# Column-half weight loads in order of use, first statistics held back, and spaced loads of the third and fourth tile, in a fused attention and expert kernel on eight cores

## The diff under test

Each weight matrix is laid out by column halves on the host, so that a half is one contiguous row of a partition. The order of the opening loads is changed. The statistics rows and the masks wait for the first tile. The column means are taken by quarters of 256 columns. The memsets go from GpSimd to VectorE. In each later set of four tiles, the loads of the third and fourth wait until the first and second have had their first key group projected. The order of the opening's projections in `reckon()` and its estimated durations are changed accordingly; the whole static order follows from them. The list `STATS` is written otherwise, its first 16 entries are the same.

```diff
-OPENING = [("WL", 0, 0), ("XL", 0), ("WL", 2, 0), ("XQ", 0), ("WL", 1, 0), ("XL", 1), ("XL", 2), ("XL", 3), ("WL", 0, 1), ("WL", 2, 1),
-           ("LL",), ("WL", 1, 1)]
+OPENING = [("WL", 0, 0), ("XL", 0), ("WL", 1, 0), ("XL", 1), ("WL", 0, 1), ("WL", 2, 0), ("XQ", 0), ("WL", 1, 1),
+           ("XL", 2), ("XL", 3), ("WL", 2, 1), ("LL",)]
...
# reckon()
-        put(("XL", a), "POOL", 1100, (done("KP", a - NXB, 3, 1), 200), (done("VP", a - NXB, 3, 1), 200), (OPENING[-1], 0))
-        put(("load", "XL", a), "DMA", 7000, (("XL", a), 1000))
+        put(("XL", a), "POOL", 1100, (done("KP", a - NXB, 3, 1), 200), (done("VP", a - NXB, 3, 1), 200), (OPENING[-1], 0), *([(done("KP", a - 2, 0, 1), 200)] if a % NXB > 1 else []))
+        put(("load", "XL", a), "DMA", 6500, (("XL", a), 1000))
...
-        for w in (0, 2, 1):
-            fill("CM", (w, hf), 8 * MM, ("CE", w, hf), "DVE", 4450, (("load", "WL", w, hf), 2000))
+        for w in (0, 1, 2):
+            for n in (2 * hf, 2 * hf + 1):
+                fill("CM", (w, n), 4 * MM, ("CE", w, n), "DVE", 2300, (("load", "WL", w, hf), 2000))
...
-    rq(0)
-    rb(0), rb(1)
-    kq(0, 0)
-    qq(0, 0)
-    vv(0, 0)
-    kq(1, 0)
-    vv(1, 0)
-    rb(2), rb(3)
-    for a in (2, 3):
-        kq(a, 0)
-        vv(a, 0)
-    for a in range(4):
-        kq(a, 1)
-    qq(0, 1)
-    latents()
-    for a in range(4):
-        kq(a, 2)
-    qq(0, 2)
-    for a in range(4):
-        vv(a, 1)
-    for a in range(4):
-        kq(a, 3)
-    qq(0, 3)
+    for g in (0, 1):
+        kq(0, g)
+    vv(0, 0)
+    for g in (0, 1):
+        kq(1, g)
+    vv(1, 0)
+    rq(0)
+    for g in (0, 1):
+        qq(0, g)
+    for g in (2, 3):
+        for a in (0, 1):
+            kq(a, g)
+    for a in (0, 1):
+        vv(a, 1)
+    for a in (2, 3):
+        rb(a)
+    for a in (2, 3):
+        kq(a, 0)
+        vv(a, 0)
+    for a in (2, 3):
+        kq(a, 1)
+    for g in (2, 3):
+        qq(0, g)
+    latents()
+    for a in (2, 3):
+        kq(a, 2)
+    for a in (2, 3):
+        vv(a, 1)
+    for a in (2, 3):
+        kq(a, 3)
...
# weights
-    wk = inp("wk", [128, NCH * DM])
+    wk = inp("wk", [2, 128, NCH * 512])
-    wk_sb = sb("wk_sb", [128, NCH, DM], BF16)
+    wk_sb = sb("wk_sb", [128, 2, NCH, 512], BF16)
...
# SP queue
-            sp.dma_start(out=mask_sb[:, :, :], in_=masks[:, :, :]).then_inc(S["ld_c"], 16)
...
+                    if n == 0:
+                        sp.wait_ge(S["ld_x0"], 16)
+                        sp.dma_start(out=mask_sb[:, :, :], in_=masks[:, :, :]).then_inc(S["ld_m"], 16)
...
# GpSimd: memsets removed, and
+                            if a % NXB > 1:
+                                g.wait_ge(S["p_k"], nth["KP", a - 2, 0, 1])
...
-                        g.dma_start(out=dst[:, :, 512 * hf:512 * (hf + 1)],
-                                    in_=src[:, :].rearrange("p (c n) -> p c n", c=NCH)[:, :, 512 * hf:512 * (hf + 1)]).then_inc(S[f"ld_w{w}{hf}"], 16)
+                        g.dma_start(out=dst[:, hf, :, :].rearrange("p c n -> p (c n)"), in_=src[hf, :, :]).then_inc(S[f"ld_w{w}{hf}"], 16)
...
# VectorE, at its start
+            v.memset(mean_b[:, :], 1.0 / DM).then_inc(S["d_ms"], 1)
+            v.memset(vsb[:, :, :, :, :], 1.0).then_inc(S["d_ms"], 1)
+            v.memset(lk_sb[:, :, :], 0.0)
+            v.memset(lv_sb[:, :, :, :], 0.0)
...
-                    part = (wk_sb, wv_sb, wq_sb)[w][:, :, 512 * hf:512 * (hf + 1)]
-                    v.tensor_tensor(part, part, fbank(("CM", w, hf)).unsqueeze(1).broadcast_to([128, NCH, 512]), ALU.subtract).then_inc(S["d_cm"], 1)
+                    part = (wk_sb, wv_sb, wq_sb)[w][:, q // 2, :, 256 * (q % 2):256 * (q % 2 + 1)]
+                    v.tensor_tensor(part, part, fbank(("CM", w, q))[:, 0:256].unsqueeze(1).broadcast_to([128, NCH, 256]), ALU.subtract).then_inc(S["d_cm"], 1)
```

More of the change, by code:

```diff
@@ L86 @@
 PART_BEFORE = {c: next((d for d in reversed(PARTS[:PARTN[c]]) if CHAINS[d][:2] == CHAINS[c][:2]), None) for c in PARTS}
-OPENING = [("WL", 0, 0), ("XL", 0), ("WL", 2, 0), ("XQ", 0), ("WL", 1, 0), ("XL", 1), ("XL", 2), ("XL", 3), ("WL", 0, 1), ("WL", 2, 1),
-           ("LL",), ("WL", 1, 1)]
+OPENING = [("WL", 0, 0), ("XL", 0), ("WL", 1, 0), ("XL", 1), ("WL", 0, 1), ("WL", 2, 0), ("XQ", 0), ("WL", 1, 1),
+           ("XL", 2), ("XL", 3), ("WL", 2, 1), ("LL",)]
 SEGS = [(c, j) for c in range(len(CHAINS)) for j in range(CHAINS[c][2], CHAINS[c][3])]
 SEGN = {x: n for n, x in enumerate(SEGS)}
-STATS = [4 * t for t in range(4)] + [m for m in range(16) if m % 4] + [4 * t for i_ in QORDER[1:] for t in range(4 * i_, 4 * i_ + 4)] + [m for m in range(16, 64) if m % 4]
+STATS = [0, 4, 8, 12, 1, 2, 3, 5, 6, 7, 9, 10, 11, 13, 14, 15]
+STATS += [4 * t for i_ in QORDER[1:] for t in range(4 * i_, 4 * i_ + 4)] + [m for m in range(16, 64) if m % 4]
 STATN = {m: n for n, m in enumerate(STATS)}
@@ L114, in piece_count @@
 def piece_count(item):
-    return {"LK": 1, "LV": 1, "CM": 4, "RB": 1, "RBQ": 1, "KP": 4, "QP": 4, "VP": 4, "OP": 4, "N": 1, "TR": 1, "LG": 1, "RK": 1}[item[0]]
+    return {"LK": 1, "LV": 1, "CM": 2, "RB": 1, "RBQ": 1, "KP": 4, "QP": 4, "VP": 4, "OP": 4, "N": 1, "TR": 1, "LG": 1, "RK": 1}[item[0]]
 def reckon():
@@ L144, in reckon @@
         put(x, "POOL", 2700 if x[0] == "LL" else 900, *([(OPENING[n - 1], 0)] if n else []), *([(("load", *OPENING[n - 2]), 100)] if n >= 2 else []))
-        put(("load", *x), "DMA", {"WL": 7000, "LL": 2000, "XL": 7000, "XQ": 7000}[x[0]], (x, 1000))
+        put(("load", *x), "DMA", {"WL": 6400, "LL": 2500, "XL": 6400, "XQ": 6400}[x[0]], (x, 1000))
     for a in range(NXB, NXT):
-        put(("XL", a), "POOL", 1100, (done("KP", a - NXB, 3, 1), 200), (done("VP", a - NXB, 3, 1), 200), (OPENING[-1], 0))
-        put(("load", "XL", a), "DMA", 7000, (("XL", a), 1000))
+        put(("XL", a), "POOL", 1100, (done("KP", a - NXB, 3, 1), 200), (done("VP", a - NXB, 3, 1), 200), (OPENING[-1], 0), *([(done("KP", a - 2, 0, 1), 200)] if a % NXB > 1 else []))
+        put(("load", "XL", a), "DMA", 6500, (("XL", a), 1000))
     for n, i in enumerate(QORDER):
@@ L151, in reckon @@
             put(("XQ", i), "POOL", 1100, (OPENING[-1], 0), *([(done("QP", QORDER[n - NXQ], 3, 1), 200)] if n >= NXQ else []))
-            put(("load", "XQ", i), "DMA", 7000, (("XQ", i), 1000))
+            put(("load", "XQ", i), "DMA", 6500, (("XQ", i), 1000))
         put(("CLQ", i), "SP", 60, *([(("QE", QORDER[n - 1], 3, 1), 100)] if n else []))
@@ L156, in reckon @@
     for n, m in enumerate(STATS):
-        put(("XS", m), "SP", 60, *([(("XS", STATS[n - 1]), 0)] if n else []), *([(("ST", STATS[n - 2]), 100)] if n >= 2 else []))
+        put(("XS", m), "SP", 60, *([(("load", "XL", 0), 2000)] if n == 0 else []), *([(("XS", STATS[n - 1]), 0)] if n else []), *([(("ST", STATS[n - 2]), 100)] if n >= 2 else []))
         put(("load", "XS", m), "DMA", 1800, (("XS", m), 500))
@@ L160, in reckon @@
     for a in range(NXT):
-        put(("CL", a), "SP", 120, *([(("KE", a - NXB, 3, 1), 100)] if a >= NXB else []))
+        put(("CL", a), "SP", 120, *([(("KE", a - NXB, 3, 1), 100)] if a >= NXB else [(("load", "XL", a - 1), 2000)] if a else []))
         put(("load", "CL", a), "DMA", 900, (("CL", a), 500))
@@ L171, in kq @@
             fill("KP", (a, g, s), 8 * MM, ("KE", a, g, s), "DVE", 1450 if s == 0 else 2350,
-                 (("load", "XL", a), 2000), (("CE", 0, g // 2), 150), (("load", "CL", a), 2000),
+                 (("load", "XL", a), 2000), (("CE", 0, g), 150), (("load", "CL", a), 2000),
                  *([(("RBE", a), 0)] if a >= NRAW else []))
@@ L178, in qq @@
             fill("QP", (i, g, s), 8 * MM, ("QE", i, g, s), "DVE", 1450 if s == 0 else 2350,
-                 (("load", "XQ", i), 2000), (("CE", 2, g // 2), 150), (("RBQE", i), 0))
+                 (("load", "XQ", i), 2000), (("CE", 2, g), 150), (("RBQE", i), 0))
         put(("QS", i, g), "POOL", 1500, (("QE", i, g, 1), 100))
@@ L185, in vv @@
             fill("VP", (a, tb, hf), 8 * MM, ("VE", a, tb, hf), engine, ns,
-                 (("load", "XL", a), 2000), (("CE", 1, hf), 150), (("RS", a), 0), (("RSQ", a // 4), 0))
+                 (("load", "XL", a), 2000), (("CE", 1, 2 * hf), 150), (("CE", 1, 2 * hf + 1), 150), (("RS", a), 0), (("RSQ", a // 4), 0))
         put(("VS", a, hf), "POOL", 1000, (("VE", a, 3, hf), 200))
@@ L514 @@
 SEMS = (
[1 row of a table removed]
[1 row of a table added]
     "ld_x0 ld_x1 ld_x2 ld_x3 ld_t0 ld_t1 ld_t2 ld_t3 ld_kv0 ld_kv1 ld_kv2 ld_kv3 ld_kv4 "
     "st_k0 st_k1 st_v0 st_v1 st_x0 st_x1 st_g0 st_g1 st_g2 st_g3 "
-    "g_ms "
     "p_lk p_lv p_cm p_rb p_rbq p_k p_q p_v p_s p_a p_n p_o p_t p_l p_r "
     "a_rate a_v a_exp a_rate2 a_gate a_x "
-    "d_lk d_lv d_cm d_stat d_tab d_tabq d_att d_k d_q d_v d_mask d_acc d_nrm d_o d_st2 d_xn d_xt d_tc d_top d_pos d_m d_x "
+    "d_ms d_lk d_lv d_cm d_stat d_tab d_tabq d_att d_k d_q d_v d_mask d_acc d_nrm d_o d_st2 d_xn d_xt d_tc d_top d_pos d_m d_x "
```

(65 more changed lines are left out.)

## What the kernel has to compute

```python
x = x + attn(layernorm(x), Wq, Wk, Wv, lat_k, lat_v, W_lk, W_lv, W_out)   # x: 2 x 8192 x 1024 f32
x = x + ffn(layernorm(x), Wg, W1, W2, W3)                                 # 8 experts, top 2, hidden 2048

def attn(x, ...):                # 16 heads of 64
    q, k, v = x @ Wq, x @ Wk, x @ Wv
    q, k = rope(q), rope(k)
    k, v = concat(k, lat_k @ W_lk), concat(v, lat_v @ W_lv)   # 8 latent keys, open to all
    # token t sees keys up to the end of its page of 16
    return softmax(mask(q @ k.T / 8)) @ v @ W_out
```

## Where the time went without the edit

| | value |
|---|---|
| median of 3 runs | 2453.15 us (2445.18 to 2453.36) |
| time of the profiled execution | 2451.45 us |
| span of its slowest core (core 7) | 2448.4 us |
| spans of cores 0 to 3 | 2384.6 to 2415.6 us |
| spans of cores 4 to 7 | 2415.0 to 2448.4 us |
| TensorE, matmul busy | 2109.1 us (86%) |
| ScalarE busy | 1566.0 us (64%) |
| VectorE busy | 1169.1 us (48%) |

### Its profile

One profiled execution on the slowest core, in us unless ns is written; L12 is line 12 of the kernel. 1 busy time (PEld: TensorE's weight loads), 2 busy tenths in 40 slices (PEclk: granted clock), 3 DMA queues, 4 the chain that ended last, 5 costly groups with the idle time before them and its releaser, 6 DMA issues. The chain is left out here.

```text
span 2448.4 us, 83519 instructions; the slowest of 8 cores (2384.6 to 2448.4 us)
## 1 busy us (share of the span) xinstructions
PE 2109.1 (86%) x36516; PEld 1429.8 (58%) x36524; DVE 1169.1 (48%) x2086; ACT 1566.0 (64%) x1950; POOL 368.3 (15%) x526
## 2 busy tenths in 40 slices
PE   3589688999898999899999898479899999999970
PEld 1234244445444555445455445269899999999970
DVE  4577456434224454234454442554535544534636
ACT  0037257999797999898889789025455555556540
POOL 2211101110201010110010110133111111111105
PEclk8799899999899999999999999679999999999995
DMA  9965957664446335566344454268788888889879
GB/s 172 181 209 164 225 165 219 188 164 148 136 128 162 108 113 163 172 151 167 111 129 145 156 126 109 91 133 171 134 139 140 147 145 139 137 141 155 137 254 311
DMA packets 162774, 384.93 MB, mean 157 GB/s; under 512 B 33776, under 2 KB 51568, under 8 KB 159728
## 3 DMA queue, kind: packets, MB, share of 16 engines
q0 software_dynamic: 72704, 193.76, 40.8%
q1 hardware_dynamic: 89712, 185.84, 25.2%
HBM read 431.63 MB, written 77.96 MB: 208 GB/s over the span
## 5 line engine op out<-in xcount | busy, mean ns | idle before, releaser
L1305 ACT ACTIVATE prob<-ps 128x1024 bf16<-128x1024 f32 (+3 forms) x1024 | 826.3, 878 | 147.9 <-PE ps L1099 110.3
L1123 PEld LDWEIGHTS ps<-vseg,prob 64*128 64x128 bf16 x17408 | 405.6, 95 | 213.0 <-issue 57.5
L1123 PE MATMUL ps<-vseg,prob 64*128 64x65 bf16 x17408 | 476.7, 192 | 59.3 <-issue 27.6
L1099 PE MATMUL ps<-qsl,kseg 64*128 64x512 bf16 (+3 forms) x2560 | 450.2, 354 | 23.4 <-ACT prob L1305 13.6
L1644 DVE TENSOR_TENSOR hid<-hid,ps 128x1024 bf16<-128x1024 bf16 x256 | 312.6, 1221 | 320.8 <-ACT hid L1327 320.8
L1327 ACT ACTIVATE hid<-ps 128x1024 bf16<-128x1024 f32 x256 | 262.2, 1024 | 272.1 <-PE ps L1227 272.1
L1051 PE MATMUL ps<-xb,wk_sb 128*128 128x512 bf16 x1024 | 284.4, 395 | 18.6 <-DMA xb<-xt 5.0
L1221 PE MATMUL ps<-xtm,ring 128*128 128x0 bf16 x4096 | 274.7, 221 | 22.8 <-DVE xtm L1626 12.8
L1099 PEld LDWEIGHTS ps<-qsl,kseg 64*128 64x128 bf16 x2560 | 126.0, 94 | 287.7 <-issue 203.0
L1071 PE MATMUL ps<-wv_sb,xb 128*128 128x512 bf16 x1024 | 279.8, 391 | 14.8 <-DVE rot_sb L1418 9.0
L1305 ACT ACTIVATE prob<-ps,rate 128x1024 bf16<-128x1024 f32 (+1 forms) x256 | 261.9, 1091 | 26.5 <-PE ps L1099 16.7
(11 more groups left out here) (167 smaller groups left out, 1454.4 us busy)
## 6 DMA issues: line engine op xcount, KB each, us to landing
ring<-wuvy POOLq DMA_DIRECT2D x192, 512.0 KB, 6.4
vseg<-v_scr SPq DMA_DIRECT2D x160, 260.0 KB, 4.1
kseg<-k_scr SPq DMA_DIRECT2D x160, 256.0 KB, 3.2
xs<-xr SPq DMA_DIRECT2D x64, 512.0 KB, 5.7
v_scr<-vsb POOLq DMA_DIRECT2D x32, 520.0 KB, 5.0
xb<-xt POOLq DMA_DIRECT2D x16, 1024.0 KB, 15.4
k_scr<-rot_sb POOLq DMA_DIRECT2D x128, 128.0 KB, 4.9
x<-xr SPq DMA_DIRECT2D x16, 512.0 KB, 4.2
```

Of the source, the lines that this page charges most:

```text
L1099: m = pe.matmul(pS[h][:, hd, cols(u)], kseg[64 * hd:64 * (hd + 1), s % NKV, k0:k0 + 128], qsl[64 * hd:64 * (hd + 1), c % NQS, cols(u)])
L1123: m = pe.matmul(pA[:, hd, 65 * qb:65 * (qb + 1)], prob[part[hd], slot, h, hd, 128 * qb:128 * (qb + 1)], vseg[part[hd], s % NKV, (kb + h) % ...
L1305: a.activation(out, pS[h][:, :, cols(u)], AF.Exp, scale=scale).then_inc(S["a_exp"], 1)
```

## A guess before measuring

The prediction took the opening to be bound by its transfers. About 11 us there, about 5 us in the second set and 0 to 2 us later were summed to 16 to 17 us of 2453: 2437 us, range 2417 to 2455.

## On the chip

New time over old: 0.9884, so faster.

| | before | with the change |
|---|---|---|
| median | 2452.6 us (4 runs, 2445.18 to 2453.36) | 2421.32 us (4 runs, 2414.92 to 2429.16) |
| ratio | 1 | 0.9884, 95% interval 0.9851 to 0.9917 |
| time of the profiled execution | 2451.45 us | 2429.16 us |
| span of its slowest core | 2448.4 us | 2427.3 us |
| mean of the eight spans | 2417.2 us | 2401.3 us |

The kernel became 31 us faster (20 to 37 us by the interval). Timed again beside the kernel before, the same kernel took 2426.9 and 2431.3 us against 2443.1 to 2452.1 us, which is 16 us between the means (a ratio of 0.993), so the first figure lies high in what the change gives. Some executions, in which a die ran at a lower granted clock, took some per cent longer; the times and ratios here leave them out.

What follows compares the result with a forecast made beforehand.

Steps and rivals of the forecast that it cites:

- What counts is when the last weight half is there: Opening: arrival of the last weight half, 128.4 us before, decides; 5 us earlier by the start, 5 us more by the transfers.
- queries, keys and values that are reordered, not fewer: Opening: the first attention products need the same operands in another order; no gain of its own was given.
- The opening, 11 us: Opening, called bound by its transfers: about 11 us gained from an earlier last weight half.
- weight loads that start earlier: Start of the opening: first weight load at about 1 us instead of 5.76; last weight half 5 us earlier.
- the wait behind it: Opening, behind the first centring product: centring by quarters halves the 4.5 us wait.
- 5 us for whole rows instead of 2 KB pieces: Opening's weight loads: 5 us more from whole 16 KB rows and from fewer transfers sharing the engines.
- The spacing of the later tile loads: Second set of four tiles, 250 to 310 us: spacing tiles three and four frees about 5 of 19 idle us.
- The sum, 16 to 17 us: Whole kernel: all gains together take 16 to 17 us off 2453 us, giving 2437 us.
- 0 to 2: Later sets of four tiles: their loads hide behind attention, so the gain is 0 to 2 us.
- The way to the other side: Whole kernel: recomputed order brings queries later, stalled loads delay three sets by 4 us each; 2465 us; slower had chance 0.08.

## Review

### Why the prediction was right in its range and wrong in its reasons

The main cause of the measured gain, 31 us (2452.6 to 2421.3 us) and 16 us when timed again, is the order in which the opening's projections are done, and in it the place of one item: the last query group of the first query tile. In the kernel before it was projected last of all, after all keys and values of four tiles. The latent scores of four head pairs need it, and every later score stands behind them, so ScalarE did no exponential from 274 to 325 us. With that one group moved forward and nothing else changed, the kernel took 0.9932 (0.9894 to 0.9970) of the time before, some 17 us less. The order alone gave 2424.9 and 2431.3 us against 2443.1 to 2452.1 us. With every part of the change except the order, the ratio was 1.0033 (0.9997 to 1.0070). The place of that group is thus worth some 17 us (7 to 26 by the interval), as much as the whole change gave when it was timed again (2426.9 and 2431.3 us); the other half of the first 31 us has no cause shown.

Point by point:

- "What counts is when the last weight half is there": this is the step that failed. In the changed kernel the first product of the last half came at 111.0 us instead of 128.4, 17 us earlier where 10 were forecast, and yet the first exponential came 9 us later (156 us instead of 147, mean of the eight cores). With the old order and all else of the change, the last half was asked for at 92.4 us instead of 115.9, and the kernel was no faster. A queue that is busy all the time does not show that its end sets anything; the reader has to follow the item that the waiting stage needs.
- The first attention products need "queries, keys and values that are reordered, not fewer": true, and passed over. It was taken as a reason to give the reordering nothing, and it was worth the most. The row to look at was the latent product at 325.11 us, which had waited 8.49 us for the reload of the queries, right behind a stretch in which ScalarE worked 14.41 of 60 us.
- The opening, 11 us, of which 5 by weight loads that start earlier because the fills before them move to VectorE: the start was even earlier than said (first product at 12.6 us, forecast 17, before 29.3), and the wait behind it fell from 4.5 to 1.2 us. But alone on the old order, the early start made the kernel slower, with a ratio of 1.0034 (1.0015 to 1.0052). The rest of that term, 5 us for whole rows instead of 2 KB pieces, was right for the loads and is open for the time. Halves land in 12.9 to 16.9 us instead of 16.5 to 21.8, and attention is 8 us further at the 81st exponential, but the ratios (0.9884 and, timed again, 0.993 with whole rows; 0.9937 without) do not resolve a gain.
- The spacing of the later tile loads, 5 us of the 19 idle us of TensorE at 250 to 310 us: the idle time did go (56.28 us of work instead of 40.75), but mostly by the order: 52.80 us with the order alone, 54.48 without the spacing rule. The rule alone brought it to 44.76 us, close to the 5 us forecast, and that did not reach the time (all but the first on core 7). The spacing alone on the kernel before gave 0.9987 (0.9958 to 1.0015), and the changed kernel without it gave 0.9928 (0.9901 to 0.9955). On the new order it may still be worth some us.
- The sum, 16 to 17 us (its terms, 11, 5 and 0 to 2, add up to 16 to 18): half of the first measurement of 31 us, and equal to the second of 16 us. As the terms were the wrong ones, this fit is luck.
- The way to the other side, later stages that give time back as the static order is recomputed, did happen in part. At the 201st exponential the changed kernel is 28 us ahead, at the end of attention 17. By the 201st, the kernel before has done 856 projection products and the changed one 804 (one core, counted in the trace); at 0.227 us each (16 in 3.63 us) the 52 missing ones are 12 us of work that is done later instead. The stretch from the 201st exponential to the last one takes 1060 instead of 1050 us on the mean of the cores.

What stays open: whether whole rows and spacing add some us to the order (none of the pairs resolves it), why the first timing gave 31 us and the second 16, and why the early start alone lost 0.3%. The new order with the last query group put back to its end was not run, so that the group's place carries the whole of the order's gain is inferred from the equal size of the two. Part of the 31 us is the slowest core: the mean of the eight spans fell by 22 us from the profiled execution before (2417.2) to the four executions after (2395.2).

### What to carry to other kernels

Where a static order feeds a second stage, look for the moment when that stage stands still and trace back the one operand it lacks; moving that item cost nothing here and was worth more than faster loads. A load queue at full use is no proof of a bound: test it by making the loads earlier with the order kept. And count progress in items of the next stage (exponentials done) rather than in busy shares, since it shows where a gain arises and how much of it is only work put off.

### What the runs showed of the hardware

In the changed kernel some cores ran at a third level of the granted clock, between 1.2 and 2.4 GHz: 0.8125 of full speed from about 138 to 297 us (with short drops to half). It showed on cores 2, 3, 4 and 5 in the first profile and on cores 2 and 3 in the second, and in no profile of the kernel before or of the seven other variants. Windows of the changed kernel, core 4 and then core 7 of the same execution:

```profile
140.00:160.00 20.00, 19.58 (x91) 9.07 (x92) 6.28 (x10) 6.37 (x10) 4.04 (x6) 0.81 0.91 178
240.00:260.00 20.00, 19.16 (x291) 9.01 (x290) 12.59 (x35) 16.39 (x29) 0.80 (x1) 0.81 0.73 221
```

```profile
140.00:160.00 20.00, 18.69 (x140) 8.70 (x138) 6.57 (x11) 11.09 (x16) 2.74 (x4) 1.00 1.02 235
240.00:260.00 20.00, 19.20 (x327) 9.65 (x324) 14.46 (x44) 17.19 (x29) 0.77 (x1) 1.00 0.82 239
```

On core 4 it set in during 20.53 us of unbroken value projections that began at 128.21 us. Such a stretch alone does not explain it, as core 7 had one of 19.13 us from 124.75 us and still ran at 1.00 (timelines of TensorE, core 4 and then core 7).

```profile
128.21 20.53 PE L1072 MATMUL ps<-wv_sb,xb 128*128 128x512 bf16 x78 [4.51 <-ACT vsb L1285]
```

```profile
124.75 19.13 PE L1072 MATMUL ps<-wv_sb,xb 128*128 128x512 bf16 x80 [3.52 <-ACT vsb L1285]
```

The four cores with it reached the 201st exponential at 437 us on the mean, the four without at 421 us. In the kernel before, the same two groups of cores reached it at 456 and 458 us. At the end of attention the four with the level are 12 us earlier than in the kernel before, the four without it 23 us, so the lower clock probably takes back part of the gain on those cores. The Trainium skill, "TensorE: Matmul & The Clock Gate", Part 1, section "Seeing it yourself", tells of a peak-current limiter that takes a whole die to 13/16 of the clock, which is this figure. The level agrees with the trace; the extent does not, as cores 0 and 1, and 6 and 7, on the same dies stayed at 1.00 in the same execution.
